# State scan with four products by B on GpSimd from rows that come by DMA, and 24 more filler matmuls on TensorE

### What is the reference?

```python
# the scan block, for each sequence (l = 256 tokens, d = 256 channels, n = 16 states)
proj = x @ W_in                                   # x_s, z, B_s, C_s, dt
x_s  = silu(conv1d(x_s) + conv_b)
dt   = softplus(dt @ W_dt + b_dt)
A    = -exp(A_log)
for t in range(l):
    dA = exp(dt[t][:, None] * A)                  # d x n
    h  = dA * h + dt[t][:, None] * B_s[t] * x_s[t][:, None]
    y[t] = (h * C_s[t]).sum(over n)
y = (y + x_s * D) * silu(z)
out = layernorm(x + y @ W_out)
```

### What was edited?

- The product by B of states 5, 8, 11 and 14 is made by GpSimd into a ring of its own, `DbuP`, four steps ahead of the scan. Its rows of B come from DRAM: all 32 rows of B and C are written there in place of 16, and four DMAs of 128 KB each spread one row over the partitions, between the DMAs of the rows of C.
- TensorE no longer spreads those four rows, and VectorE makes 12 products in place of 16.
- `Hs` becomes a ring of three, so the scan of state n waits for the product by C of state n-3 and no longer n-2.
- `FILL_AT` adds 24 filler matmuls ahead of 12 steps, one to three before each: in the tree (`turn_b`, `leaf_sum`, `load_r`), in the first layer, and two before a `keys` step of the second layer.

```diff
--- before.py
+++ after.py
@@ -35,6 +35,9 @@
 INNER = HALVES * P
 TAPS = 4
 ROW_GROUPS = (0, 2, 8, 16)
+POOL_STATES = (5, 8, 11, 14)
+POOL_LEAD = 3
+DVE_STATES = tuple(n for n in range(NSTATE) if n not in POOL_STATES)
 RANK = 8
 
 DEPTH = 8
@@ -171,6 +174,10 @@
     "keys": 0, "queries": 0, "out": 1, "up": 0, "down": 0, "turn1": 1, "turn_y": 2, "turn2": 1, "turn_x": 2, "gelus":
     0, "scan": 14}
 
+FILL_AT = {
+    ("turn_b", -1, 1): 1, ("leaf_sum", -1, 0): 2, ("leaf_sum", -1, 1): 2, ("load_r", -1, 0): 2,
+    ("load_r", -1, 1): 3, ("turn1", 0, 0): 2, ("keys", 0, 0): 2, ("turn_k", 0, 0): 2, ("scores", 0, 0): 2,
+    ("keys", 0, 1): 2, ("turn_y", 0, 1): 2, ("keys", 1, 1): 2}
 
 def in_order():
     steps = [(at[t], t, what, -1) for t in range(TILES) for *at, what in TREE_STEPS]
@@ -221,8 +228,21 @@
 
         Dt, Dtu, U, Zs, Zg, Th = (halves(n) for n in ("Dt", "Dtu", "U", "Zs", "Zg", "Th"))
         Ab, Ex, Lg, Hi = (halves(n) for n in ("Ab", "Ex", "Lg", "Hi"))
-        Dbu, Hs, Hc = ([v[:, r * HALVES:(r + 1) * HALVES, :] for r in range(2)]
-                       for v in (halves(n, 2) for n in ("Dbu", "Hs", "Hc")))
+        def ring(name, copies):
+            rows = halves(name, copies)
+            return [rows[:, r * HALVES:(r + 1) * HALVES, :] for r in range(copies)]
+
+        Dbu, DbuP, Hs, Hc = ring("Dbu", 2), ring("DbuP", 2), ring("Hs", 3), ring("Hc", 2)
+        Bsb = sbuf("Bsb", len(POOL_STATES) * S).rearrange("p (n s) -> p n s", s=S)
+
+        def product_of(n):
+            if n in POOL_STATES:
+                return DbuP[POOL_STATES.index(n) % 2]
+            return Dbu[DVE_STATES.index(n) % 2]
+
+        def made(n):
+
+            return sum(m <= n for m in DVE_STATES)
         BCf = sbuf("BCf", S)
         Crow = sbuf("Crow", NSTATE * S).rearrange("p (n s) -> p n s", n=NSTATE)
 
@@ -263,11 +283,12 @@
         dt_w, dt_wc, conv_w, d_diag, bc_done, bc_kept, bc_out = sems(
             "dt_w", "dt_w_copied", "conv_w", "d_diag", "bc_done", "bc_kept", "bc_out")
         rows_in = [sem(f"rows_in{i}") for i in range(len(ROW_GROUPS) - 1)]
+        b_rows_in = [sem(f"b_rows_in{i}") for i in range(2)]
         dt_done, abs_exp_ln, hi_ready, rest_ready, dt_ready = sems(
             "dt_done", "abs_exp_ln", "hi_ready", "rest_ready", "dt_ready")
         conv_done, z_done, uz_tanh, uz_ready = sems("conv_done", "z_done", "uz_tanh", "uz_ready")
-        da_zero, b_spread, dbu_ready, da_ready, scanned, hc_ready, hc_last, hc_used = sems(
-            "da_zero", "b_spread", "dbu_ready", "da_ready", "scanned", "hc_ready", "hc_last", "hc_used")
+        da_zero, b_spread, dbu_ready, dbu_pool, da_ready, scanned, hc_ready, hc_last, hc_used = sems(
+            "da_zero", "b_spread", "dbu_ready", "dbu_pool", "da_ready", "scanned", "hc_ready", "hc_last", "hc_used")
         scan_folds, scan_folds_kept, y_gated, y_proj, y_squares, y_rstd, y_normed = sems(
             "scan_folds", "scan_folds_kept", "y_gated", "y_proj", "y_squares", "y_rstd", "y_normed")
         o_var, o_rstd, xa_ready, xa_squares, xa_rstd = sems("o_var", "o_rstd", "xa_ready", "xa_squares", "xa_rstd")
@@ -325,11 +346,14 @@
             sync.dma_start(Wa[:, rest], wa[:, rest]).then_inc(wout_in, 16)
 
             sync.wait_ge(bc_kept, 1)
-            sync.dma_start(bc_rows[1], BCf[NSTATE:2 * NSTATE, :]).then_inc(bc_out, 16)
+            sync.dma_start(bc_rows.rearrange("r n s -> (r n) s"), BCf[0:2 * NSTATE, :]).then_inc(bc_out, 16)
             sync.wait_ge(bc_out, 16)
             for i, (n0, n1) in enumerate(zip(ROW_GROUPS, ROW_GROUPS[1:])):
                 src = bc_rows[1:2, n0:n1, :].rearrange("r n s -> r (n s)").broadcast_to((P, (n1 - n0) * S))
                 sync.dma_start(Crow[:, n0:n1, :].rearrange("p n s -> p (n s)"), src).then_inc(rows_in[i], 16)
+                for j in ((0, 1), (2, 3), ())[i]:
+                    b_row = bc_rows[0:1, POOL_STATES[j], :].broadcast_to((P, S))
+                    sync.dma_start(Bsb[:, j, :], b_row).then_inc(b_rows_in[j // 2], 16)
             sync.dma_start(Cs[:, tail], const[:, tail]).then_inc(const_in, 16)
             for l in range(LAYERS):
                 sync.dma_start(Wl[:, l, :], wl[l]).then_inc(wl_in[l], 16)
@@ -391,8 +415,16 @@
                 pool.wait_ge(scanned, n + 1)
                 if n >= 2:
                     pool.wait_ge(hc_used, n - 1)
-                pool.tensor_tensor(Hc[n % 2], Hs[n % 2], Crow[:, n:n + 1, :].broadcast_to((P, HALVES, S)),
+                pool.tensor_tensor(Hc[n % 2], Hs[n % 3], Crow[:, n:n + 1, :].broadcast_to((P, HALVES, S)),
                                    ALU.mult).then_inc(hc_ready, 1)
+                if n + POOL_LEAD + 1 in POOL_STATES:
+                    state = n + POOL_LEAD + 1
+                    j = POOL_STATES.index(state)
+                    if j % 2 == 0:
+                        pool.wait_ge(b_rows_in[j // 2], 32)
+                    if j >= 2:
+                        pool.wait_ge(scanned, POOL_STATES[j - 2] + 1)
+                    pool.tensor_tensor(DbuP[j % 2], Dtu, Bsb[:, j:j + 1, :].broadcast_to((P, HALVES, S)), ALU.mult).then_inc(dbu_pool, 1)
 
             pool.memset(Va, 0.0).then_inc(va_zero, 1)
             pool.wait_ge(const_in, 16)
@@ -661,19 +693,22 @@
             def inputs(n):
                 dve.wait_ge(b_spread, n // 2 + 1)
                 if n >= 2:
-                    dve.wait_ge(scanned, n - 1)
+                    dve.wait_ge(scanned, DVE_STATES[DVE_STATES.index(n) - 2] + 1)
                 row = Brow[n // 2 % 2][:, n % 2:n % 2 + 1, :].broadcast_to((P, HALVES, S))
-                dve.tensor_tensor(Dbu[n % 2], Dtu, row, ALU.mult).then_inc(dbu_ready, 1)
+                dve.tensor_tensor(product_of(n), Dtu, row, ALU.mult).then_inc(dbu_ready, 1)
 
             inputs(0)
             for n in range(NSTATE):
-                if 1 <= n < NSTATE - 1:
+                if n >= 1 and n + 1 in DVE_STATES:
                     inputs(n + 1)
-                dve.wait_ge(dbu_ready, n + 1)
+                if n in POOL_STATES:
+                    dve.wait_ge(dbu_pool, POOL_STATES.index(n) + 1)
+                else:
+                    dve.wait_ge(dbu_ready, made(n))
                 dve.wait_ge(da_ready, n + 1)
-                if n >= 2:
-                    dve.wait_ge(hc_ready, n - 1)
-                dve.tensor_tensor_scan(Hs[n % 2].rearrange(flat), Da[n % 2].rearrange(flat), Dbu[n % 2].rearrange(flat), 0.0,
+                if n >= 3:
+                    dve.wait_ge(hc_ready, n - 2)
+                dve.tensor_tensor_scan(Hs[n % 3].rearrange(flat), Da[n % 2].rearrange(flat), product_of(n).rearrange(flat), 0.0,
                                        ALU.mult, ALU.add).then_inc(scanned, 1)
                 if n == 0:
                     inputs(1)
@@ -681,7 +716,7 @@
             dve.wait_ge(scanned, NSTATE)
             dve.wait_ge(rows_in[-1], 16)
             dve.wait_ge(hc_used, NSTATE - 2)
-            dve.tensor_tensor(Hc[(NSTATE - 1) % 2], Hs[(NSTATE - 1) % 2], Crow[:, NSTATE - 1:NSTATE, :].broadcast_to((P, HALVES, S)),
+            dve.tensor_tensor(Hc[(NSTATE - 1) % 2], Hs[(NSTATE - 1) % 3], Crow[:, NSTATE - 1:NSTATE, :].broadcast_to((P, HALVES, S)),
                               ALU.mult).then_inc(hc_last, 1)
             dve.wait_ge(uz_tanh, 2)
             dve.scalar_tensor_tensor(Zs.rearrange(flat), Zg.rearrange(flat), 1.0, bank[5], ALU.add, ALU.mult).then_inc(uz_ready, 1)
@@ -896,6 +931,8 @@
             def spread_b(pair):
 
                 for n in (2 * pair, 2 * pair + 1):
+                    if n in POOL_STATES:
+                        continue
                     pick = ident[0:2 * NSTATE, n:n + 1].broadcast_to((2 * NSTATE, P))
                     ins = mm(Brow[pair % 2][:, n % 2, :], pick, BCf[0:2 * NSTATE, :], True, True)
                 ins.then_inc(b_spread, 1)
@@ -939,7 +976,7 @@
                 pe.wait_ge(*((hc_ready, n + 1) if n < NSTATE - 1 else (hc_last, 1)))
                 mm(bank[7], quarter, Hc[n % 2].rearrange("p h s -> p (h s)"), False, n == NSTATE - 1, True).then_inc(hc_used, 1)
                 if n % 2 and n < NSTATE - 5:
-                    pe.wait_ge(dbu_ready, n + 3)
+                    pe.wait_ge(dbu_ready, made(n + 2))
                     spread_b((n + 5) // 2)
                 centre = Cs[:, CS["centre"]]
                 if n == 2:
@@ -981,6 +1018,8 @@
             mm(b0[1][:, 0:EXPERTS], Wd[0:EXPERTS, WD["b1"]], ident[0:EXPERTS, 0:EXPERTS], True, True).then_inc(b1_turned, 1)
             for what, l, t in ORDER:
                 w, wp = (v[:, min(max(l, 0), LAYERS - 1), :] for v in (Wl, Wp))
+                free = {"turn_b": b1[1], "leaf_sum": R[1], "load_r": R[1], "turn_k": b0[1], "scores": b0[1]}.get(what, (b1 if what in ("turn1", "keys") else b0)[t])
+                keep_warm(free, FILL_AT.get((what, l, t), 0))
 
                 if what == "y_out":
                     if t == 0:
```

### What did one profiled run look like?

The page is one execution under the profiler, slowest core; times in us unless marked ns, Lnnn a source line. Parts: engine busy times, 40 slices in busy tenths (PEclk is TensorE's granted clock), DMA queues, the critical chain, the costliest instruction groups (busy, mean ns, idle before and its releaser), DMA issues.

```text
span 173.6 us, 2767 instructions; the slowest of 8 cores (166.2 to 173.6 us)
## 1 busy us (share of the span) xinstructions
PE 150.2 (87%) x999; PEld 95.4 (55%) x999; DVE 92.8 (53%) x244; ACT 75.9 (44%) x237; POOL 67.6 (39%) x101
## 2 busy tenths in 40 slices
PE   7999999999679797688898999989898989798570
PEld 2358544545238363366576566657575757387460
DVE  2146998999976370323242534352534453357973
ACT  2265444446546462333244554445543644355120
POOL 2273237666644401502334316332534251732311
PEclk9999999999999957955589999999999999999975
DMA  4937999940000000000000000000000000000000
GB/s 84 220 119 100 330 300 313 356 174 2 0 0 2 0 4 0 0 0 0 0 4 0 0 4 0 0 4 4 0 4 0 0 4 0 0 0 0 0 19 15
DMA packets 2799, 8.95 MB, mean 52 GB/s; under 512 B 321, under 2 KB 1249, under 8 KB 2530
## 3 DMA queue, kind: packets, MB, share of 16 engines
q1 hardware_dynamic: 2786, 8.77, 17.3%
HBM read 8.62 MB, written 0.15 MB: 51 GB/s over the span
## 4 chain that ended last, share of the span: by engine, by line
PE 49%; DVE 22%; POOL 10%; ACT 7%; issue 7%; DMA 2%; SPq 1%; POOLq 0%; DVEq 0%; ACTq 0%
PE psum L866 45%; DVE Hs L676 8%; POOL hr L425 4%; ACT Ht L523 3%; PE psum L978 3%; DMA Cs<-const 2%; POOL rs L358 2%; DVE Dbu L666 2%; POOL Hc L394 1%; ACT sq L441 1%; DVE T L851 1%; ACT Ys L577 1%; DVE Att L779 1%; POOL ex L431 1%; DVE X L645 1%
## 5 line engine op out<-in xcount | busy, mean ns | idle before, releaser
L866 PE MATMUL psum<-idle 128*128 128x512 bf16 (+1 forms) x111 | 36.4, 420 | 1.4 <-DVE idle L624 1.0
L358 POOL TENSOR_TENSOR rs<-ss,mhalf 128x1 f32<-128x1 f32 x28 | 15.3, 548 | 35.3 <-ACT sq L441 35.2
L394 POOL TENSOR_TENSOR Hc<-Hs,Crow 128x512 f32<-128x512 f32 x15 | 19.0, 1269 | 16.2 <-DVE Hs L676 12.7
L866 PE MATMUL psum<-Ht,Wl 128*128 128x128 f32 x112 | 22.2, 326 | 3.2 <-ACT Ht L523 2.7
L479 ACT ACTIVATE psum<-Dt,Aneg 128x255 f32<-128x255 f32 x32 | 13.9, 467 | 17.4 <-DVE Hs L676 15.6
L866 PEld LDWEIGHTS psum<-Ht,Wl 128*128 128x128 f32 x112 | 16.4, 211 | 7.8 <-ACT Ht L523 6.3
L425 POOL TENSOR_TENSOR hr<-hv,mhalf 128x8 f32<-128x8 f32 x8 | 13.2, 1647 | 19.1 <-DVE hv L784 19.1
L676 DVE TENSOR_TENSOR_SCAN Hs<-psum,Dbu 128x512 f32<-128x512 f32 x16 | 19.4, 1216 | 0.4 <-POOL Hc L394 0.4
L866 PEld LDWEIGHTS psum<-idle 128*128 128x128 bf16 x111 | 12.2, 113 | 12.3 <-issue 5.4
L866 PE MATMUL psum<-Hc,Cs 128*128 128x512 f32 x32 | 16.9, 622 | 2.4 <-POOL Hc L394 2.4
L523 ACT ACTIVATE Ht<-psum,Cs 128x128 f32<-128x128 f32 x16 | 7.3, 457 | 11.4 <-PE psum L978 11.1
(11 more groups left out here) (195 smaller groups left out, 264.2 us busy)
## 6 DMA issues: line engine op xcount, KB each, us to landing
Wl<-wl SPq DMA_DIRECT2D x4, 705.0 KB, 16.5
Wd<-wd SPq DMA_DIRECT2D x1, 1092.0 KB
Crow<-bc_rows SPq DMA_DIRECT2D x1, 1024.0 KB, 11.3
Crow<-bc_rows SPq DMA_DIRECT2D x1, 768.0 KB, 8.6
Cs<-const SPq DMA_DIRECT2D x1, 679.0 KB, 13.4
Wa<-wa SPq DMA_DIRECT2D x1, 512.0 KB, 6.9
Wb<-wb SPq DMA_DIRECT2D x1, 384.5 KB, 7.0
Wa<-wa SPq DMA_DIRECT2D x1, 256.0 KB, 7.1
```

Source lines behind the costliest of these rows:

```text
L358: pool.tensor_tensor(rs[:, t:t + 1], ss[:, t:t + 1], mhalf[:, 0:1], ALU.pow).then_inc(done, 1)
L394: pool.tensor_tensor(Hc[n % 2], Hs[n % 2], Crow[:, n:n + 1, :].broadcast_to((P, HALVES, S)), ALU.mult).then_inc(hc_ready, 1)
L866: return pe.matmul(dst, weights, rows, start=start, stop=stop, skip_group_check=shared)
```

### How fast was the old version?

| what | value |
|---|---|
| time of three runs | 175.91, 180.5, 688.45 us (median 180.5) |
| the profiled execution's own time | 175.45 us |
| its span, slowest core (core 1) | 173.6 us |
| spans of cores 0 to 7 | 166.2, 173.6, 172.7, 170.2, 170.8, 169.1, 170.2, 172.5 us |
| their mean granted TensorE clock | 0.967, 0.921, 0.921, 0.961, 0.943, 0.961, 0.944, 0.954 |
| busy share on core 1 | PE 87%, DVE 53%, ACT 44%, POOL 39% |

### Faster or slower?

The changed kernel took 166.57 to 170.98 us in four runs (median 167.55 us), against 175.31 to 180.5 us before (one run of 688.45 us aside). The profiled execution took 166.57 us; its cores ended between 163.1 and 164.8 us, where those of before ended between 166.2 and 173.6 us. The slowest core gained 8.8 us and the fastest 3.1 us.

The account below looks back on a forecast made before the run. VectorE limits the scan; the slowest core, by TensorE's clock, sets the time. Forecast 169.8 us (range 165.5 to 174.5), between 166.2 - 2.5 + 0.7 + 1.85 = 166.3 and 172.7 - 2.5 + 1.0 + 1.85 = 173.1 us.

Parts of the forecast that it names:

- The prediction's mechanism: TensorE from 72 to 88 us: slowest core sets the time, core 0 ended 7.4 us earlier; fillers go into idle gaps.
- every core keeping its clock: Whole kernel, TensorE never at 0.50: 166.2 - 2.5 + 0.7 + 1.85 = 166.3 us.
- The cost of the fillers: TensorE's steps with added fillers: 0.245 us per filler, some 0.7 us of path for all 24.
- the prediction's sum for one remaining fall: One core still loses its clock in the first layer: 172.7 - 2.5 + 1.0 + 1.85 = 173.1 us.
- The scan's term: Scan: four products off VectorE save 2.7 us, GpSimd close to balance with VectorE, so 2.5 us won.
- The third tile for the state: Scan: a third Hs tile may take the 0.4 us of idle time in front of VectorE's scans.

### Why was the prediction right, and which of its terms were off?

**The main cause of the gain is that TensorE kept its full clock from the tree to the second layer; the 24 fillers did that.** With the 24 fillers as the only change the kernel took 169.09 us against 175.76 us of the kernel before on the same chip, a ratio of 0.970 (0.961 to 0.978). With the change to the scan as the only one it took 175.13 us, in most runs no better than before. Both together took 167.55 us, a ratio of 0.950 (0.941 to 0.958) to the kernel before. In the profile of before, seven of eight cores ran a stretch between 68 and 92 us at a granted clock of 0.50, that is 1.2 GHz, and two of them another stretch between 60 and 68 us (below, such a stretch is called a fall); a core with the first kind alone ran the four layers in 73.58 us, where the core that kept 1.00 took 68.88 us. After the change no core leaves 1.00 between 28 and 100 us.

**The prediction's mechanism held.** It said that the slowest core sets the time, that it loses 7.4 us against the one core that kept its clock, that fillers in TensorE's gaps of 0.46 and 0.62 us would hold the clock, and that the scan gives some 2.5 us. What it saw as a possibility, every core keeping its clock, for 166.3 us, is what came: 166.57 us in the profiled execution and 166.96 us in another. It gave 169.8 us since it counted on falls that would remain. Filling the gaps of one stretch alone leaves just those: with the ten fillers of the tree no core of the profiled execution fell in the tree but one of eight fell in the first layer, and its layers took 72.51 us in place of 68.88 us; with the fourteen of the layers none fell there but six of eight in the tree, and the tree took up to 22.14 us in place of 18.88 us. With both sets none of 32 profiled cores fell in either. The fastest executions took 168.69, 167.98 and 166.57 us in this order. The two together are what was underrated.

The Trainium skill (TensorE: Matmul & The Clock Gate, Part 1: The HAM clock gate) says that the throttled state is the default and that "activity releases the throttle". By that rule idle time of TensorE, and not any slowness of its own work, is what the fillers have to remove. The trace agrees: the levels seen are 0.50 and 1.00, and matmuls whose results nobody reads kept it at 1.00.

**The cost of the fillers was mis-sized.** The prediction charged 0.7 us of path for the 24; measured it is nothing. From the first product behind the scan to the first layer's transpose a core took 18.89 us without them (at full clock) and 18.88 us with them, and the four layers took 68.88 and 68.86 us. They went into gaps that another engine ended: two of them last 0.60 us ahead of the tree's leaf sum, and yet that step starts 0.84 us after the start of the transposes in front of it (61.30 and 62.14 us), as on the core of before that kept its clock (64.08 and 64.92 us). In the prediction's sum for one remaining fall the fillers stood at 1.0 us, with no reason given for the difference.

**The scan's term was right in size, and by luck in its parts.** Predicted 2.5 us, measured 2.64 us on every core (32.56 to 29.92 us from the first scan to the first product behind the scans). VectorE alone gained more: its last scan ended 26.2 us after the start of the first, where it had been 30.1 us. The prediction saw that four instructions of 1.27 us on GpSimd nearly fill the time of three states, and took 0.2 us off the 2.7 us of the four products for it, or 0.6 us with the 0.4 us that the third state tile might bring. It did not say that GpSimd would then set the end, and it does: from 29.39 to 45.89 us it idles 0.19 us in all, while VectorE waits 1.32 us before its own last product. Before the change, after it, with three states on GpSimd and with two state tiles, the first product behind the scans starts 2.17 to 2.18 us after the end of GpSimd's last product by C. With three states on GpSimd in place of four that product ended 0.23 us earlier and the interval was 29.69 us, 0.23 us shorter. The third tile for the state was to take 0.4 us; with two tiles VectorE waited 2.5 us for GpSimd's products by C, and the interval was 30.28 us, 0.36 us longer.

**The 166.3 us for a clock that holds on every core agreed with the measured time partly by luck.** Core 0 took 166.2 us before, with its clock held from the scan to the last layer, and 164.8 us after. The scan gave it 2.64 us and the fillers took none of the 0.7 us, but its first scan started 0.21 us later and its end, behind the last variance of the fourth layer, took 27.4 us in place of 26.4 us.

**What took the scan's gain away where it stood alone.** Without the fillers a shorter scan didn't show in the time: in nine of twelve executions the slowest core had a mean clock of 0.894 to 0.904, where the slowest core of the profiled kernel before had 0.921. In the profiled one, a core that fell twice ended at 173.2 us and one that never fell at 162.4 us. Why the slowest core falls twice so often with the new scan, and less often with the old, no run here tells: the first fall comes at about 58 us, behind the scan, and TensorE's load in the scan is one suspect that wasn't tried.

**What the prediction didn't see.** The slowest core is now set at other places. Core 0 after the change does its last matmuls at half clock; on core 1 the clock falls only when TensorE has no more work:

```profile
core 0: us, PE busy (x) PEld busy (x) DVE busy (x) ACT busy (x) POOL busy (x), PEclk, DMA share, GB/s
...
150.00:154.00 4.00, 2.60 (x22) 2.36 (x20) 3.60 (x16) 0.63 (x1) 1.65 (x1) 1.00 0.00 0
154.00:158.00 4.00, 3.38 (x14) 2.92 (x15) 2.92 (x11) 1.08 (x3) 0.73 (x2) 0.61 0.06 16
158.00:162.00 4.00, 1.42 (x7) 1.13 (x6) 2.66 (x10) 0.00 (x0) 0.38 (x2) 0.50 0.00 0
```

```profile
core 1: us, PE busy (x) PEld busy (x) DVE busy (x) ACT busy (x) POOL busy (x), PEclk, DMA share, GB/s
...
154.00:158.00 4.00, 2.76 (x19) 2.31 (x19) 3.21 (x11) 1.08 (x3) 0.73 (x2) 1.00 0.06 16
158.00:162.00 4.00, 0.00 (x0) 0.00 (x0) 2.29 (x9) 0.00 (x0) 0.74 (x2) 0.73 0.01 3
```

From the last variance of the fourth layer to the end core 0 takes 164.8 - 137.4 = 27.4 us and core 1 163.1 - 137.1 = 26.0 us. By this comparison the stretch at half clock, which the 24 fillers don't reach, costs the slowest core 1.4 us; no run filled it. In the slower executions another cost stands above it: the last core of the one of 170.98 us ended at 169.1 us with a mean clock of 0.972, which looks like a core that starts its scan 5 us late, as the next but one section shows; no trace of that execution was kept.

### What carries over to other kernels?

In a kernel on eight cores a half-speed stretch of TensorE that strikes some cores in some executions counts nearly in full, since the slowest core sets the time; look for it in the granted clock of every core by windows, and compare with the core that never fell. Here fillers in gaps that another engine ends cost no path, but each stretch with gaps needs its own: remove the falls of one and those of the next are left. And when work moves to an idle engine, ask what that engine's whole row of instructions adds up to: here the fourth state made it the limit, and three were 0.23 us better than four.

### What did the hardware show beyond that?

Cores with the same program and the same busy share part ways. With the changed scan and no fillers, core 0 and core 3 were busy for 11.70 and 11.11 of 14 us from 56 to 70 us; the busier one was the one at half clock, and its busy time is larger since its matmuls are longer. A busy share read after a fall tells nothing of what brought the fall.

There is a third place with slow work, ahead of the scan, and on some cores the granted clock doesn't show it. On core 1 of the kernel with two Hs tiles the first scan starts at 24.23 us, on core 2 at 19.57 us. TensorE's matmuls of the convolution, first core 1, then core 2:

```profile
10.06 2.08 PE L901 MATMUL psum<-Xt,Wdt 128*128 128x256 f32 x4
...
15.77 5.63 PE L901 MATMUL psum<-Xt,Wk 128*128 128x256 f32 x16
```

```profile
9.78 1.36 PE L901 MATMUL psum<-Xt,Wdt 128*128 128x256 f32 x4
...
12.99 3.72 PE L901 MATMUL psum<-Xt,Wk 128*128 128x256 f32 x16
```

The same matmuls take 5.63 and 3.72 us, while the windows of core 1 give a clock of 1.00 throughout. The trace of core 1 holds no record of the clock before 19.7 us (core 2: 10.3 us), and the view gives 1.00 where there is none. That it was the clock is shown by core 0 of the kernel with three states on GpSimd: there the clock is on record, 0.50 from 10 to 15 us, and the four matmuls take the same 2.08 us and the sixteen 5.53 us. Core 1 ends at 169.8 us, core 2 at 163.6 us. One core with its first scan at 23.3 to 24.4 us is in the profiles of four of the six experiments: that of the scan alone, of the layers' fillers, of two Hs tiles and of three states. In the first 20 us of a trace the length of one matmul of known shape is the better sign of the clock.
